# A two-layer graph network: three early products moved to the end of the edge stage, the padding tile left out, last messages made tile by tile, h and x read back later

### What does this kernel compute?

```python
h = relu(layernorm(x))
x = x + L0(h, bases, w_comp, h_bias, norm, src, dst, etype)      # 8 bases, 32 relations
h = relu(layernorm(x))
# L1, mish(v) = v * tanh(softplus(v))
e   = concat([h[src], h[dst], edge_attr])                        # 21250 x (512 + 512 + 64)
m   = mish(mish(e @ W1 + b1) @ W2 + b2)                          # edge stage
agg = segment_sum(m, dst)
u   = mish(concat([h, agg]) @ W3 + b3)                           # node stage
y   = h + u @ W4 + b4
x   = x + layernorm(y) * gamma + beta
```

### Which lines change?

The third products of tiles 7, 8 and 9 are made at the end of the edge stage, in the PSUM banks of the first edge product, once that has done its last tile. So that their left sides live so long, the transposed h of these three tiles lies where x was (`ht_late`), and the parts of the third weights where h was. x and h are stored to DRAM in `node_products` before that memory is written, and read back in `node_mlp`, where GpSimd now adds beta to x after its other work. The product of tile 6 moves into step -2. The 168th tile is left out of the edge stage, the last group has three tiles, and its second activation, its multiplication and its sums go tile by tile. Some semaphores of layer 0 are merged.

```diff
+Z3_LATE = 7
+REAL = -(-E // P)
...
+    x1_rows = nc.dram_tensor("x1_rows", [N, D], F32, kind="Internal").ap()
+    x1_v = x1_rows.rearrange(by_tile, p=NP)
+    h1_rows = nc.dram_tensor("h1_rows", [N, D], F32, kind="Internal").ap()
+    h1_v = h1_rows.rearrange(by_tile, p=NP)
...
+        with ExitStack() as kept:
+            ht_late = sbuf(kept, "ht_late", [P, NT, D], F32R)
         x1 = sbuf(whole, "x1", [NP, NT, D])
...
+            with ExitStack() as kept:
+                w3a_hi = sbuf(kept, "w3a_hi", [P, KC, D], F32R)
+                w3a_lo = sbuf(kept, "w3a_lo", [P, KC, D], F32R)
             h1 = sbuf(st, "h1", [NP, NT, D])
             with ExitStack() as early:
                 w1_hi = sbuf(early, "w1_hi", [P, 2 * KC, D], F32R)
             z3a = sbuf(st, "z3a", [NP, NT, D])
             with ExitStack() as early:
-                ht_lo = sbuf(early, "ht_lo", [P, NT, KC, NP], F32R)
+                w1_lo = sbuf(early, "w1_lo", [P, 2 * KC, D], F32R)
             aggt = sbuf(st, "aggt", [P, KC, NPAD])
...
                 with ExitStack() as early:
-                    ht_hi = sbuf(early, "ht_hi", [P, NT, KC, NP], F32R)
-                    w3a_hi = sbuf(early, "w3a_hi", [P, KC, D], F32R)
-                    w3a_lo = sbuf(early, "w3a_lo", [P, KC, D], F32R)
-                    first_half = (ht_hi, ht_lo, w3a_hi, w3a_lo, b3b, z3a, z3_mm, z3_at)
+                    ht_early = sbuf(early, "ht_early", [P, 2, Z3_LATE, KC, NP], F32R)
+
+                    def ht(t, part):
+                        if t < Z3_LATE:
+                            return ht_early[:, part, t, :, :]
+                        return ht_late[:, 2 * (t - Z3_LATE) + part, 0:KC * NP]\
+                            .rearrange("p (c n) -> p c n", c=KC)
+
+                    first_half = (ht, w3a_hi, w3a_lo, b3b, z3a, z3_mm, z3_at)
...
+            for t in range(0, NT, 2):
+                for own in NP_CUTS:
+                    eng.dma_start(x1_v[own, t:t + 2, :], x1[own, t:t + 2, :]).then_inc(x1_out, 16)
             eng.wait_ge(w1_lo_at, KC)
...
             for t in range(NT):
+                if t % 2 == 0:
+                    eng.wait_ge(h_at, t + 2)
+                    for own in NP_CUTS:
+                        eng.dma_start(h1_v[own, t:t + 2, :], h1[own, t:t + 2, :]).then_inc(h1_out, 16)
                 eng.wait_ge(ab_at, 2 * t + 1)
                 for own in NP_CUTS:
                     eng.dma_start(xa_v[own, t, :], rows_a[own, t % 2, :]).then_inc(ab_out[t % 2], 16)
...
             for t in range(NT):
                 eng.wait_ge(tp_done, t + 1)
                 view = tp[:, t % 2, :].rearrange(by_chunk, c=KC)[:, :, 0:NP]
-                eng.activation(ht_hi[:, t, :, :], view,
+                if t == Z3_LATE:
+                    eng.wait_ge(x1_out, 16 * NT)
+                eng.activation(ht(t, 0), view,
                                ACT.Copy).then_inc(ht_hi_at, 1)
                 if t > 0:
                     high_part(t - 1)
...
                     eng.wait_ge(edge_in, 64)
                     eng.activation(w2_hi[:, :, :], w1ab[:, KC:CH, :], ACT.Copy).then_inc(edge_hi, 1)
                     eng.activation(wc_hi[:, :], rawc[:, :], ACT.Copy).then_inc(edge_hi, 1)
-                if t == 4:
+                if t == NT - 1:
                     eng.wait_ge(w3a_in, 48)
+                    eng.wait_ge(h1_out, 16 * NT)
                     eng.activation(w3a_hi[:, :, :], w1ab[:, 0:KC, :], ACT.Copy).then_inc(w3a_hi_at, 1)
             high_part(NT - 1)
...
-        return (pz2 if t in (4, 5) else pg)[0:NP, t % 2, :]
+        bank = pz1 if t >= Z3_LATE else pz2 if t in (4, 5) else pg
+        return bank[0:NP, t % 2, :]
+
+    def tiles_in(i, d):
+
+        whole = isinstance(i, int) and i == 0 and d == GROUPS - 1
+        return REAL - (GROUPS - 1) * TG if whole else TG
+
+    def is_last(i, d):
+        return isinstance(i, int) and i == 0 and d == GROUPS - 1
...
         def sum_products(i, d, k):
-            if k == 0:
-                eng.wait_ge(msg, grp(i, d) + 1)
+            if not general and k >= tiles_in(i, d):
+                return
+            if k == 0 or is_last(i, d) and not general:
+                eng.wait_ge(msg, grp(i, d) + 1 + k)
             t = tile(i, d, k)
...
+        def third_products(t0, t1):
+            for t in range(t0, t1):
+                if t < Z3_LATE:
+                    wait(eng, z3_at, t - 1 if t > 5 else t - 3)
+                else:
+                    eng.wait_ge(z1_at, T if general else REAL)
+                    eng.wait_ge(z3_at, max(Z3_LATE, t - 1))
+                first_half_products(eng, first_half, t, first_half_acc(t))
...
         def step(i, d, j):
             if there(j, 0):
                 hidden_products(i, d, 1)
+            if j == GROUPS:
+                third_products(Z3_LATE, Z3_LATE + 1)
             if there(j, -2):
                 sum_products(i, d - 2, 0)
                 sum_products(i, d - 2, 1)
...
+            if j == -2:
+                third_products(6, Z3_LATE)
...
+            if j == GROUPS:
+                third_products(Z3_LATE + 1, NT)
 
         third_products(Z3_EARLY, 5)
         if general:
-            third_products(5, NT)
-            eng.wait_ge(z3_at, NT)
+            third_products(5, Z3_LATE)
+            eng.wait_ge(z3_at, Z3_LATE)
             steps(eng, plain_step, -3, GROUPS + 1)
+            third_products(Z3_LATE, NT)
         else:
             step(0, -3, -3)
             third_products(5, 6)
             step(0, -2, -2)
-            third_products(6, 8)
             step(0, -1, -1)
-            third_products(8, NT)
             step(0, 0, 0)
-            eng.wait_ge(z3_at, NT)
+            eng.wait_ge(z3_at, Z3_LATE)
             steps(eng, step, 1, GROUPS + 1)
+            eng.wait_ge(wx_in[TG - 1], 16 * GROUPS)
...
+        def last_messages():
+
+            n = REAL - (GROUPS - 1) * TG
+            s = (GROUPS - 1) % 2
+            own = [slice(k * D, (k + 1) * D) for k in range(n)]
+            eng.wait_ge(sum_mm, (GROUPS - 2) * TG)
+            for k in range(n):
+                eng.wait_ge(z2_at, (GROUPS - 1) * TG + k + 1)
+                eng.activation(U2[:, s, own[k]], X2[:, s, own[k]], ACT.Sigmoid, scale=-1.0)\
+                    .then_inc(sig2, 1)
+            for k in range(n):
+                eng.wait_ge(sig2, GROUPS + k)
+                eng.activation(U2[:, s, own[k]], U2[:, s, own[k]], ACT.Arctan).then_inc(arc2, 1)
+            for k in range(n):
+                eng.wait_ge(arc2, GROUPS + k)
+                eng.activation(U2[:, s, own[k]], U2[:, s, own[k]], ACT.Sin, bias=quarter[:, :],
+                               scale=-2.0).then_inc(sin2, 1)
...
+            if j == GROUPS:
+                last_messages()
+            elif there(j, -1):
                 sigmoid_2(i, d - 1)
...
         def preactivation(i, d, k):
+            if k >= tiles(i, d):
+                return
             if k == 0 and general:
                 eng.wait_ge(x_at, grp(i, d) + 1)
             if k == 0 and not general:
-                eng.wait_ge(a_in[d % 2], count(i, d, 64))
+                eng.wait_ge(a_in[d % 2], count(i, d, 64) - 16 * (TG - tiles(i, d)))
...
+        def last_sums():
+            n = REAL - (GROUPS - 1) * TG
+            s = (GROUPS - 1) % 2
+            for k in range(n):
+                own = slice(k * D, (k + 1) * D)
+                eng.wait_ge(sin2, GROUPS + k)
+                eng.tensor_tensor(U2[:, s, own], U2[:, s, own], X2[:, s, own], ALU.mult).then_inc(msg, 1)
+            third_rows(NT - 1, NT)
+            for k in range(n):
+                sum_up(0, GROUPS - 1, k)
...
-            if j == -1:
-                third_rows(6, 8)
...
             step(0, -4, -4)
             step(0, -3, -3)
             third_rows(Z3_EARLY, 5)
             step(0, -2, -2)
-            third_rows(5, 6)
+            third_rows(5, Z3_LATE)
             step(0, -1, -1)
             step(0, 0, 0)
-            third_rows(8, NT)
             eng.wait_ge(agg_zero, 1)
-            steps(eng, step, 1, GROUPS + 1)
+            steps(eng, step, 1, GROUPS)
+            third_rows(Z3_LATE, NT - 1)
+            step(0, GROUPS + 1, GROUPS + 1)
...
+            for t in range(0, NT, 2):
+                for own in NP_CUTS:
+                    eng.dma_start(h1[own, t:t + 2, :], h1_v[own, t:t + 2, :]).then_inc(h1_back, 16)
+            for t in range(0, NT, 2):
+                for own in NP_CUTS:
+                    eng.dma_start(x1[own, t:t + 2, :], x1_v[own, t:t + 2, :]).then_inc(x1_back, 16)
+            eng.wait_ge(h1_back, 16 * NT)
+            eng.wait_ge(x1_back, 16 * NT)
...
-                if t == 0:
-                    eng.wait_ge(rows_in[2], 32)
+            eng.wait_ge(rows_in, 96)
+            eng.wait_ge(x1_back, 16 * NT)
+            for t in range(NT):
                 eng.tensor_tensor(x1[:, t, :], x1[:, t, :], rows[:, 2, :], ALU.add).then_inc(f1, 1)
...
+                if g == 0:
```

(74 more changed lines are left out.)

67 lines of the change are left out of this document (26 added, 41 removed).

### Where does the old version spend its time?

How to read it: one execution, slowest core, us unless ns; L and a number is a source line. 1 busy time by engine, 2 the same in 40 slices (tenths; PEclk the granted TensorE clock), 3 DMA queues, 4 the chain that set the end, 5 groups by cost and what they waited for, 6 DMA issues and landing times. The chain is left out here.

```text
span 1513.8 us, 23543 instructions
## 1 busy us (share of the span) xinstructions
PE 1377.4 (91%) x7408; PEld 1152.0 (76%) x7408; DVE 1016.5 (67%) x1861; ACT 869.3 (57%) x758; POOL 487.7 (32%) x511
## 2 busy tenths in 40 slices
PE   4788888999998797899999999999999999997784
PEld 2777776777776575778888888888888888886563
DVE  7777776544444764577777777777777777763356
ACT  8200000333332223498888888888888888885561
POOL 2677775310000013433333333333333333300420
PEclk9999999999999799999999999999999999997796
DMA  6677776222221634233333333233333333200202
GB/s 147 186 207 207 206 219 173 66 81 70 77 77 49 202 122 134 86 88 89 87 95 94 95 92 87 87 89 89 87 94 87 88 87 91 84 16 2 76 1 68
DMA packets 65628, 154.41 MB, mean 102 GB/s; under 512 B 12890, under 2 KB 13442, under 8 KB 65578
## 3 DMA queue, kind: packets, MB, share of 16 engines
q0 software_dynamic: 26880, 88.10, 20.2%
q1 hardware_dynamic: 37756, 64.76, 15.1%
q10 hardware_dynamic: 942, 0.94, 0.2%
HBM read 140.89 MB, written 12.87 MB: 102 GB/s over the span
## 5 line engine op out<-in xcount | busy, mean ns | idle before, releaser
L1394 POOL DMA_INDIRECT X<-xa_rows,src_idx x168 | 161.7, 963 | 500.4 <-DVE U L1255 412.4
L1075 PE MATMUL pz<-w_hi,h_hi 128*128 128x512 f32 x672 | 272.5, 405 | 0.0
L1075 PE MATMUL pz<-w_hi,h_lo 128*128 128x512 f32 x672 | 263.4, 392 | 0.0
L1075 PE MATMUL pz<-w_lo,h_hi 128*128 128x512 f32 x672 | 262.5, 391 | 0.0
L441 ACT ACTIVATE wb_hi<-coef 128x512 fp32r<-128x512 f32 x64 | 40.5, 632 | 352.9 <-PEq L498 209.2
L322 PE MATMUL l_ps<-S,rows 128*128 128x128 f32 x1344 | 185.2, 285 | 31.2 <-DMA rows<-h_rows,src_idx 12.3
L322 PEld LDWEIGHTS l_ps<-S,rows 128*128 128x128 f32 x1344 | 162.9, 193 | 53.4 <-issue 41.5
L1255 DVE TENSOR_TENSOR U<-U,X 128x2048 f32<-128x2048 f32 x84 | 192.1, 2287 | 6.5 <-ACT U L1183 6.2
L1082 PEld LDWEIGHTS pg<-one,U 128*128 128x128 f32 x1344 | 173.7, 198 | 16.9 <-DVE U L1255 6.1
L316 POOL DMA_INDIRECT rows<-h_rows,src_idx x168 | 162.8, 969 | 57.8 <-PE l_ps L322 29.6
L1260 DVE TENSOR_TENSOR h_lo<-pt,h_hi 128x512 fp32r<-128x512 f32 x168 | 115.9, 690 | 81.7 <-ACT h_hi L1190 61.0
(11 more groups left out here) (185 smaller groups left out, 2348.5 us busy)
## 6 DMA issues: line engine op xcount, KB each, us to landing
coef<-in_bases SPq DMA_DIRECT2D x64, 256.0 KB, 2.7
ea<-in_edge_attr SPq DMA_DIRECT2D x84, 128.0 KB, 2.7
wx<-xb_parts SPq DMA_DIRECT2D x168, 64.0 KB, 1.8
xb_parts<-parts_b SPq DMA_DIRECT2D x10, 448.0 KB
w1ab<-in_w SPq DMA_DIRECT2D x4, 1024.0 KB, 6.0
rows<-h_rows,src_idx POOLq DMA_INDIRECT x168, 3.7
dst_b<-in_dst_e SPq DMA_DIRECT2D x42, 64.0 KB, 2.4
X<-xa_rows,src_idx POOLq DMA_INDIRECT x168, 3.7
```

The source lines that it names most:

```text
L1075: mm = eng.matmul(pz2[:, k % 2, :], part[:, k % 2, c * P:(c + 1) * P], w[:, c, :], start=(n == 0), stop=(n == 3 * KC - 1))
L1394: eng.indirect_dma_start(X[:, s, k * D:(k + 1) * D], None, xa_rows, bass.IndirectOffsetOnAxis(ap=src_idx[:, t:t + 1], axis=0))\
```

### How long did it take before?

| | before |
|---|---|
| time, median of 3 runs (lowest, highest) | 1517.04 us (1514.46, 1520.58) |
| the profiled execution's own time | 1515.57 us |
| its span in the trace | 1513.8 us |
| TensorE matmul busy (share of the span) | 1377.4 us (91%) |
| TensorE weight load busy | 1152.0 us (76%) |
| VectorE busy | 1016.5 us (67%) |
| ScalarE busy | 869.3 us (57%) |
| GpSimd busy | 487.7 us (32%) |
| granted TensorE clock, mean | 0.965 |
| DMA, mean over the span | 102 GB/s |

### What was predicted before the run?

TensorE was taken to bound the edge stage, 16.36 us per group of four tiles, but not its two ends; 9 (start) + 8 (end) - 4.5 (middle) = 12.5 us gained, so 1504.5 us, 8 times in 10 between 1497 and 1515.

### Did it help?

Faster: a run takes 0.54% less time than it did.

| | before | after |
|---|---|---|
| time, median (lowest, highest) | 1517.04 us (1514.46, 1520.58) | 1508.07 us (1506.61, 1509.89) |
| ratio to before, 95% interval | | 0.9946 (0.9929 to 0.9963) |
| profiled execution: its time, its span | 1515.57 us, 1513.8 us | 1509.67 us, 1507.9 us |

A forecast was written before the change was run, and what follows sets the result against it.

The forecast's parts named there:

- the start: Start of the edge stage: without the moved products ahead of the loop, 9 us gained together.
- the middle: Stage before the edges: waiting for late third weights plus stores delaying ScalarE, 4.5 us lost in the sum.
- the end: End of the edge stage: missing tile, filled waits, overlapped sums and kept clock, about 8 us gained in all.
- the products of tiles 8 and 9: Start of the edge stage, 617.38 to 624.07: without them the next hidden products begin some 6 us earlier.
- tile 7: Start of the edge stage: its product and VectorE addition go from ahead of the first messages' multiplication, 2 to 4 us more.
- the late third weights: Before the edge stage: both halves made behind the last tile's work, TensorE needs them about 5 us later, 3 us waiting.
- the stores: Storing x and h (5.1 MB) ahead of and between weight loads and row stores may delay ScalarE 1 or 2 us.
- the rival in which the stores hold up the weight loads: Middle: x's stores fill the queue, ScalarE and TensorE stand 12 us, 1519 us; slower by over 0.5% had chance 0.07.
- the three moved products: End of the edge stage: about 2.8 us each, they fill TensorE's waits (3.03, 2.91 us); the busier engine keeps its clock.
- the missing tile: End of the edge stage: leaving it out takes a quarter of a group, 4.1 us, from the path.
- the messages tile by tile: End of the edge stage: all but the last tile's sum overlap the messages, some 4 us gained.
- reading x and h back: Node stage: reading them back should hide behind that stage's products.

### Why was the prediction right, and where its terms were wrong?

The forecast was 1504.5 us, in a range from 1497 to 1515; 1508.07 us came out, and the direction was right. Its sum, 12.5 us, stood for 9.0 us by the medians (5.6 to 10.8 by the interval) and 11.0 us by the stages of the two traces behind layer 0. That it came so near is in part luck, as the errors of its terms offset each other: the start gained 3 us more than the sum had, 2.2 us more were lost in the middle, the end gained 1.5 us less, and the node stage lost 1.0 us.

**The main cause of the 9 us is the tile of padding that is no longer worked on, not the move of the third products.** The kernel before with that tile alone left out took 1510.13 us against 1515.55 us (ratio 0.9958, interval 0.9940 to 0.9976), and the whole change has 0.9946 (0.9929 to 0.9963). The move of the three products alone, with the storing and reading back that it needs, took 1513.77 us (0.9989, interval 0.9972 to 1.0006). By the stages of their traces the tile shortens the edge stage by 6.7 us, and the move gains 4.4 us in all; of these, 1.8 us show in the time, and what takes the rest stays open. What the messages made tile by tile add cannot be told in time: both end changes together took 1509.31 us.

**The prediction put the start at 9 us gained: right in kind, 12 us in size.** From the stage's first memset to the first hidden products behind the moved ones it is 50.40 us before (573.90 to 624.30) and 38.44 us after (585.68 to 624.12). It had counted 6 us for the products of tiles 8 and 9, which is what their removal gave, and 2 to 4 us for tile 7. But VectorE works through its instructions in order, and directly ahead of the first multiplication stood the additions of tiles 6 and 7, each behind a wait for its product (2.90 and 2.15 us). The multiplication's operand was ready 22.1 us behind the memset before and 22.4 us after; the multiplication came 8.1 us behind it before and 2.05 us after. In-order waits on another engine were worth more than TensorE's own 2.51 us of idle time showed.

**The prediction had 3 us of waiting for the late third weights, and 1 or 2 us more for the stores: mis-sized and misplaced; the weights cost 6.7 us, the stores nothing that shows.** The low half took GpSimd 5.41 us, TensorE stood idle for 4.20 us, and then came the first products at the lower clock, 0.63 us each instead of 0.40. From 575.1 to 582.0 the granted clock was 0.55, a mean of full speed and half of it, where it had been 1.00 in the same place before. The stage took 83.49 us for 76.80. With an early copy of the weights for the two products that stand there, it took 76.41 us and the whole kernel 1500.58 us (ratio 0.9911 to before, interval 0.9884 to 0.9937). The stores of x and h did not delay the tiles: from the first tile's activation of row parts to the tenth's it is 55.23 us before (512.62 to 567.85) and 54.48 us after (517.84 to 572.32), so the rival in which the stores hold up the weight loads for 12 us did not come about.

**The prediction let the three moved products fill the waits at the end and keep the clock: right on the clock, wrong on the fit.** The windows of the kernel after (stretch, its length, busy time and count on TensorE, its weight load, VectorE, ScalarE and GpSimd, granted clock, DMA share, GB/s) show the clock at 1.00 during the sums of the last whole group, and at 0.50 before.

```profile
1375.80:1379.60 3.80, 3.78 (x34) 3.75 (x34) 1.08 (x6) 3.77 (x7) 0.00 (x0) 1.00 0.01 2
1379.40:1383.40 4.00, 4.00 (x13) 3.12 (x13) 0.82 (x2) 1.47 (x3) 0.00 (x0) 0.58 0.00 0
```

The same view of the kernel before, during the same sums:

```profile
1379.50:1386.60 7.10, 7.01 (x32) 6.90 (x32) 1.22 (x7) 5.50 (x4) 0.00 (x0) 0.50 0.01 3
```

The sums of that group fall from 7.01 to 3.75 us. But only the product of tile 7 lies in a wait. Those of tiles 8 and 9 hold TensorE from 1379.44 to 1386.65, 7.2 us, part of it at a clock of 0.58, while the last messages' sines were done at 1380.87; and VectorE, in order again, waits 3.51 us for tile 8's product before it multiplies the messages. Counted from the sums three groups ahead of the last to the node stage's first memset, the end takes 42.39 us with the moved products and 42.20 us without them (48.92 us before): in this execution the products take what the clock gives back. In the kernel with the early copy of the weights, whose end has the same instructions, the clock did not fall during the products:

```profile
1368.20:1373.80 5.60, 5.60 (x26) 4.52 (x26) 3.31 (x6) 1.45 (x3) 0.00 (x0) 1.00 0.00 0
```

There the same stretch took 40.61 us (1339.40 to 1380.01). So the moved products are worth between nothing and 1.6 us at the end, by the clock that they get.

**The prediction gave the missing tile 4.1 us and the messages tile by tile some 4 us: the 8 us stood for 6.5 us, and the parts were mis-sized.** The tile alone gave 5.4 us by the medians and 5.65 us in that stretch (43.27 us), since the last group's multiplication (1.76 us for 2.29) and sums (5.30 us for 7.01) shrink with it; another 1.06 us came ahead of the stretch. The messages tile by tile gave 1.07 us, two of three multiplications taken off the path. The prediction had put the last group's wait down to its messages; its multiplication in fact waited on VectorE behind the sums of the group ahead, which TensorE made at the lower clock.

**The node stage, where reading x and h back was to cost nothing,** was 1.0 us longer after. GpSimd's ten additions to x, which had been spread over the stage, now run in one piece of 14.19 us, and VectorE's addition of a row, 0.69 us elsewhere, took 1.55 us during them. But with no reading back at all the node stage took 113.3 and 116.0 us in two other kernels, so whether the reading back costs anything stays open.

The Trainium skill's page "TensorE: Matmul & The Clock Gate" (section "What's actually happening") says that the slow clock is the default and that activity releases it. The trace agrees with 0.55 behind the idle 4.20 us and 1.00 behind the product of tile 7; it does not agree with the 7.01 us of sums before, which ran at 0.50 from their start to their end. The use of this has a limit: the products that kept the clock take time on the same engine.

### What carries over to other kernels?

Work that is moved into an engine's idle time is free only if it ends before the idle time would have ended; compare its duration with the moment at which the next needed operand is ready (here 7.2 us of products against sines that were done 1.4 us after they began), and look for in-order waits on the other engines that the work brings with it. When a move forces memory to be shared, price the wait for the overwritten buffer as a term of its own: here it cost 6.7 us against the 12 us that the move had gained at the start of the edge stage, and a second copy of the weights gave it back. Before filling the end of a pipeline, look for work in it that need not be done at all.

### What did the runs show of the hardware that was not expected?

**A pause of 2.7 us that comes in some executions and stays away in others.** In layer 0 VectorE's operation on a 128x168 tile runs beside two clears of memory on GpSimd. First the kernel before, then one with layer 0 unchanged from it, in which only the tile of padding is left out and the last messages are made tile by tile:

```profile
27.20 2.15 DVE L605 TENSOR_SCALAR small<-dst_rel 128x168 f32<-128x168 f32 x1
```

```profile
27.24 4.90 DVE L606 TENSOR_SCALAR small<-dst_rel 128x168 f32<-128x168 f32 x1
```

In the kernel after it took 4.89 us, and 2.15 us in the kernel with the early copy of the weights, whose layer 0 is the same as after: the two values do not follow the code. GpSimd, in the first two kernels again:

```profile
26.44 2.81 POOL L385 MEMSET G<- 128x3250 f32 x1 [23.82 <-DVE h L541]
29.18 2.91 POOL L386 MEMSET G<- 128x3250 f32 x1
```

```profile
26.49 2.81 POOL L386 MEMSET G<- 128x3250 f32 x1 [23.87 <-DVE h L542]
29.23 2.81 POOL L387 MEMSET G<- 128x3250 f32 x1
```

The short one ends at 29.35, at the seam of the two clears (29.25), the long one at 32.14, behind the second (32.04). What decides between them no row shows: VectorE's operation starts 0.75 or 0.76 us behind the first clear in all six kernels. The Trainium skill's page "SBUF — State Buffer" (section "SBUF: two separate sides") says that VectorE, in some kinds of operation, and GpSimd share one pair of ports, that whichever starts first holds it for its whole instruction and that the other fully blocks. These four durations agree with that, as VectorE's operation ends at the end of a clear both times and the second clear takes 0.10 us longer where it comes behind the short one; that this operation is of such a kind no row shows.

All that follows shifts: the mark behind layer 0 (the first activation of the first layer's weights) is 496.7 to 497.1 us in the three executions with the short one and 499.6 to 502.2 us in the three with the long one. In two of the long ones, after and the move of the products alone, the mark is a further 2.5 us late. Nearly half of that lies where layer 0's second part begins: TensorE stands still for 3.12 us in all six kernels, and behind that, in these two, thirteen products run at the lower clock (0.63 us, the first 0.79) where the others have six to eight; at the full clock one takes 0.40 us. For the rest I found no row. The profiled execution after holds the pause and that of before does not: the stages behind layer 0 differ by 11.0 us between the two, and the spans by 5.9 us only.

**Sums during which the clock did not rise, and products during which it fell.** Before, TensorE made the last two groups' sums for 7.01 us each at a granted clock of 0.50 (1.2 GHz of 2.4), without a pause in the records of either group, and the clock did not rise; after, the sums of 1375.85 ran at 1.00 and the clock fell to 0.58 during the products of tile 8 behind them, to be 1.00 again from 1383.4 on. In the kernel with the early copy of the weights it stayed at 1.00 there, with the same instructions. So the change alone does not decide the clock of that stretch.
